# Dense product, norm, routing, experts, last norm and store as one program by blocks of four tiles

**Trace summary.** How to read it: one execution, slowest core, us unless ns; L and a number is a source line. 1 busy time by engine, 2 the same in 40 slices (tenths; PEclk the granted TensorE clock), 3 DMA queues, 4 the chain that set the end, 5 groups by cost and what they waited for, 6 DMA issues and landing times. The chain is left out here.

```text
span 2975.5 us, 58439 instructions
## 1 busy us (share of the span) xinstructions
PE 2632.8 (88%) x17111; PEld 1913.5 (64%) x17111; DVE 1777.5 (60%) x4324; ACT 1457.6 (49%) x4166; POOL 1034.2 (35%) x3026
## 2 busy tenths in 40 slices
PE   3899999999999999999999699957999952999995
PEld 3788888888888888888888455533333321555553
DVE  3676676667667677677667345535666657334435
ACT  1677777777777777677777312213554411111110
POOL 2465555556556566565556211110000002000001
PEclk7999999999999999999999799978999976999998
DMA  1111111111111111111211110002332203000000
GB/s 44 35 49 48 46 46 47 45 48 45 37 49 45 48 38 48 45 49 44 50 45 37 43 50 0 1 2 45 50 49 44 37 7 108 1 0 0 0 0 28
DMA packets 253738, 107.99 MB, mean 36 GB/s; under 512 B 119440, under 2 KB 245776, under 8 KB 253424
## 3 DMA queue, kind: packets, MB, share of 16 engines
q1 hardware_dynamic: 253424, 104.30, 14.9%
HBM read 63.68 MB, written 23.59 MB: 29 GB/s over the span
## 5 line engine op out<-in xcount | busy, mean ns | idle before, releaser
L1089 DVE SCALAR_TENSOR_TENSOR dr_conv<-PS,dr_cw,dr_conv 128x256 f32<-128x256 f32 x1185 | 571.9, 483 | 264.9 <-ACT dr_conv L935 234.6
L1227 PE MATMUL PS<-Xc,dr_Wp 128*128 128x262 f32 x1584 | 443.8, 403 | 38.7 <-DMA dr_cw<-in_conv_w 34.1
L1227 PEld LDWEIGHTS PS<-Xc,dr_Wp 128*128 128x128 f32 x1584 | 273.3, 192 | 76.1 <-DMA dr_cw<-in_conv_w 35.7
L2298 PE MATMUL PS<-XT,ex_W 128*128 x640 | 289.8, 597 | 30.7 <-PEq L2285 30.7
L935 ACT ACTIVATE dr_conv<-PS,dr_cw 128x256 f32<-128x256 f32 x395 | 191.9, 486 | 203.0 <-PE PS L1227 203.0
L839 POOL TENSOR_TENSOR dr_Dm<-dr_Db 32x14 f32<-32x14 f32 (+6 forms) x896 | 226.2, 252 | 92.1 <-DMA dr_Db<-dr_am 31.6
L843 POOL TENSOR_TENSOR dr_Db<-dr_Db,dr_Dm 32x14 f32<-32x14 f32 (+6 forms) x896 | 232.2, 259 | 71.0 <-POOL dr_Dm L839 0.2
L2092 DVE TENSOR_REDUCE at_mx<-PS 128x1 f32<-128x128 f32 (+7 forms) x256 | 180.6, 752 | 125.6 <-PE PS L1967 125.6
L2073 ACT ACTIVATE at_PT<-PS 128x512 f32<-128x512 f32 (+3 forms) x384 | 170.3, 489 | 170.2 <-PE PS L1994 132.9
L2298 PEld LDWEIGHTS PS<-XT,ex_W 128*128 128x128 f32 x640 | 122.6, 192 | 153.0 <-issue 149.1
L2327 ACT ACTIVATE ex_sg<-PS 128x512 f32<-128x512 f32 x80 | 47.8, 598 | 334.4 <-PE PS L2298 334.4
(11 more groups left out here) (261 smaller groups left out, 5862.2 us busy)
## 6 DMA issues: line engine op xcount, KB each, us to landing
dr_am<-dr_AM SPq DMA_DIRECT2D x64, 256.0 KB, 2.3
dr_Tm<-dr_t SPq DMA_DIRECT2D x64, 256.0 KB, 2.9
dr_Xm<-dr_x SPq DMA_DIRECT2D x64, 256.0 KB, 3.4
dr_Wp<-in_L_W_qkv SPq DMA_DIRECT2D x96, 64.0 KB, 1.9
at_qs<-at_QP SPq DMA_DIRECT2D x96, 64.0 KB
at_ks<-at_QP SPq DMA_DIRECT2D x96, 64.0 KB
ex_W<-in_w SPq DMA_DIRECT2D x1, 2560.0 KB, 15.8
dr_Wg<-in_L_W_ab SPq DMA_DIRECT2D x18, 128.0 KB, 2.8
```

What stands on the lines that cost most here:

```text
L1089: ins = nc.vector.scalar_tensor_tensor(out, src[:, :, j:j + P], cw[:, hh, kind, j:j + 1], out, ALU.mult, ALU.add)
L1227: last = nc.tensor.matmul(bank[i % 2][:, 0:B * CW].rearrange("p (b n) -> p b n", b=B), Wp[:, k, kind, hh, :], Xc[:, (c + 2) % NC, k, :, :] ...
L2298: last = nc.tensor.matmul(bk[:], w[:, k, e, :], XT[:, k, ds(n * 4 * P, 4 * P)], start=(k == 0), stop=(k == KD - 1))
```

**Old kernel.**

| | before |
|---|---|
| time, median of 3 runs | 2979.79 us (2978.72 to 2985.05) |
| the profiled execution: time | 2977.3 us |
| its span | 2975.5 us |
| TensorE (PE) busy in the span | 88% |
| VectorE (DVE) busy | 60% |
| ScalarE (ACT) busy | 49% |
| GpSimd (POOL) busy | 35% |
| mean granted TensorE clock | 0.949 |

**Computes.**

```python
x = x + norm(delta_rule_attention(norm(x)))
x = x + norm(quantized_ffn(norm(x)))
x = x + norm(softmax_attention(norm(x)))      # its end: out @ W_dense + b_dense
x = x + norm(moe(norm(x)))

# moe, with 16 experts of width 128, the best 4 of a token taken, and a shared one of width 512
probs = softmax(xt @ w_router)
top_w, top_i = top_k(probs, 4)
cw = scattered top_w / sum(top_w)
g = silu(einsum('td,edh->teh', xt, we1)) * einsum('td,edh->teh', xt, we3)
moe_out = einsum('teh,ehd->td', g * cw[:, :, None], we2)
shared = silu(xt @ ws1) * (xt @ ws3) @ ws2
out = shared / 5 + moe_out * 4 / 5
```

**Change tried.** All behind attention becomes one program, `dense_to_output`, written out for four blocks of four tiles instead of a loop. The dense product, norm, transposes and routing of the next block are put between the experts of a block, and so are the last norm and store of the block before. The routing weights are turned, written to DRAM and read back as rows broadcast to all partitions (`cwB`), and VectorE multiplies an expert's gated product by them in front of the down step, so that all 20 experts of a block add up in the same two banks, which ScalarE then takes out. The weights of dense, router and shared experts are loaded during the feed-forward stage, those of the routed ones in four groups behind attention. Two of the divisions by row sums are put into attention. To make room, the feed-forward stage has one weight buffer less and shares two others, and a block of memsets in front of attention becomes part of it.

```diff
-    DEPTH = 4
+    DEPTH = 3
...
+            if i >= self.DEPTH:
+                sp.wait_ge(self.made, i - self.DEPTH + 1)
...
+        hT = sums[:].rearrange("p k b t -> p (k b t)").rearrange("p (i n) -> p i n", i=IT)
...
+        n2 = BlockNorm(nc, tools, ctx, "n2", ident, half, X, plain, by_tiles, bank[6:8], n1.normed)
...
+                experts.load_shared(sp)
...
-                    n2.dve_norm_x(dve, r - 1)
+                    n2.dve_norm_x(dve, r - 1, n1.transposed, 4 * r + 2)
...
-        with nc.Block() as block:
-            @block.gpsimd
-            def _(pool):
-                nc.gpsimd.memset(zrow[:], 0.0).then_inc(rows_set, 1)
-                nc.gpsimd.memset(ks[0:MR, :, :, :], 1.0).then_inc(rows_set, 1)
-                nc.gpsimd.memset(Vu[:, :, :, :, AD:], 1.0).then_inc(rows_set, 1)
...
+                nc.gpsimd.memset(zrow[:], 0.0).then_inc(rows_set, 1)
+                nc.gpsimd.memset(ks[0:MR, 0, :, :], 1.0).then_inc(rows_set, 1)
+                nc.gpsimd.memset(ks[0:MR, 1:RQ, :, :], 1.0).then_inc(rows_set, 1)
+                nc.gpsimd.memset(Vu[:, :, :, :, AD:], 1.0).then_inc(rows_set, 1)
...
+                def divide_first(b):
+                    part = (slice(None), 0, b, slice(0, 2 * P))
+                    for i in range(2):
+                        dve.wait_ge(stored[i].sem, stored[i].after(3))
+                    nc.vector.reciprocal(sums[part], sums[part]).then_inc(inverted, 1)
+                    dve.wait_ge(inverted, b + 1)
+                    nc.vector.tensor_tensor(AOT[part], AOT[part], sums[part], ALU.mult)
...
+                    if s in (11, 12):
+                        divide_first(s - 11)
...
+def dense_to_output(nc, tools, bank, ident, half, X, XT, Yt, sums, out, weights):
...
+        n3 = BlockNorm(nc, tools, ctx, "n3", ident, half, X, plain, in_place, bank[6:8], depth=4)
+        n4 = BlockNorm(nc, tools, ctx, "n4", ident, half, X, plain, None, None)
...
+                def weights_of_block(n):
+                    sp.wait_ge(cwT_copied, n + 1)
+                    sp.dma_start(A_cw[n], cwT[:]).then_inc(cw_out, 16)
+                    sp.wait_ge(cw_out, 16 * (n + 1))
+
+                def weights_of_expert(n, e):
+                    i = E * n + e
+                    if i >= RING_CW:
+                        m, f = (i - RING_CW) // E, (i - RING_CW) % E
+                        sp.wait_ge(g_ready, NE * m + NSH + f + 1)
+                    sp.dma_start(cwB[:, i % RING_CW, :].rearrange("p (t n) -> p t n", t=4),
+                                 A_cw[n].rearrange("(t e) p -> e t p", e=E)[e].partition_broadcast(P)).then_inc(cw_in[i % RING_CW], 16)
...
+                for g in range(E // weights.GROUP):
+                    weights.load_group(sp, g)
+                for n in range(NBLK):
+                    weights_of_block(n)
+                    for e in range(E):
+                        weights_of_expert(n, e)
+                        if e == 6 and n > 0:
+                            store(n - 1)
+                store(NBLK - 1)
+                sp.wait_ge(stored, 16 * B * NBLK)
...
+                def dense(n):
+                    pe.wait_ge(divided, n + 1)
+                    for j in range(4):
+                        if j >= 2:
+                            pe.wait_ge(d_added, 4 * n + j - 1)
+                        elif n > 0:
+                            if j == 0:
+                                pe.wait_ge(cwT_copied, n)
+                            else:
+                                pe.wait_ge(logits_read, n)
+                        c, b = tile(n, j)
+                        for k in range(KD):
+                            last = nc.tensor.matmul(bank[6 + j % 2][:, 0:D], AOT[:, k, b, c * P:(c + 1) * P], weights.Wdn[:, k, :],
+                                                    start=(k == 0), stop=(k == KD - 1))
+                        last.then_inc(d_ready, 1)
...
+                def router(n):
+                    pe.wait_ge(n3.laid, 4 * n + 4)
+                    for k in range(KD):
+                        last = nc.tensor.matmul(bank[6][0:E, :].rearrange("e (b n) -> e b n", b=B), weights.Wr[:, k, :], block_of(k, n),
+                                                start=(k == 0), stop=(k == KD - 1))
...
+                def turn_cw(n):
+                    pe.wait_ge(cw_ready, n + 1)
+                    nc.tensor.transpose(bank[6][0:TE, 0:P], cw[:].rearrange("p t e -> p (t e)"), ident[:]).then_inc(cw_turned, 1)
...
                 def up(n, e):
...
+                    g = NE * n + e
+                    if e == 0:
+                        pe.wait_ge(n3.laid, 4 * n + 4)
+                    if n == 0 and e >= NSH and (e - NSH) % weights.GROUP == 0:
+                        pe.wait_ge(weights.group_loaded[(e - NSH) // weights.GROUP], weights.GROUP_LOADED)
+                    if g >= 2:
+                        pe.wait_ge(g_ready, g - 1)
+                    up_half(n, e, 0)
+                    if g == 0:
+                        turn_logits(0)
+                    up_half(n, e, 1).then_inc(h_ready, 1)
...
                 def down(n, e):
...
+                    g = NE * n + e
+                    pe.wait_ge(g_ready, g + 1)
...
+                        last = nc.tensor.matmul(bank[4 + j // 2][:, (j % 2) * D:(j % 2 + 1) * D], gT[:, e % 2, j * P:(j + 1) * P],
+                                                weights.down(e), start=(e == 0 and j % 2 == 0), stop=(e == NE - 1), skip_group_check=True)
...
+                dense(0)
+                n3.pe_turn(pe, 0, d_added, 2)
+                router(0)
+                up(0, 0)
+                for n in range(NBLK):
+                    more = n + 1 < NBLK
...
+                        elif more:
+                            up(n + 1, 0)
...
+                        if e == (2 if n == 0 else 0):
+                            turn_cw(n)
+                        if more and e == 6:
+                            dense(n + 1)
+                        if more and e == 12:
+                            n3.pe_turn(pe, n + 1, d_added, 4 * (n + 1) + 2)
+                        if more and e == 13:
+                            router(n + 1)
+                        if more and e == 14:
+                            turn_logits(n + 1)
...
+                def take_y(n):
+                    act.wait_ge(y_ready, NE * (n + 1))
+                    for i in range(2):
+                        last = nc.scalar.activation(Yt[:, 2 * n:2 * n + 2, i, :], bank[4 + i][:].rearrange("p (c d) -> p c d", c=2), ACT.Copy)
+                    last.then_inc(y_taken, 1)
...
+                        if e == 0 and n > 0:
+                            take_y(n - 1)
+                        if e == (3 if n == 0 else 1):
+                            copy_cw(n)
+                        if more and e == 12:
+                            n3.act_lay(act, n + 1)
+                        if more and e == 13:
+                            copy_logits(n + 1)
+                        if more and e == 15:
+                            exp_router(n + 1)
...
+                def divide(n, k, b, count):
+                    part = (slice(None), k, b, slice(n * 2 * P, (n + 1) * 2 * P))
+                    nc.vector.reciprocal(sums[part], sums[part]).then_inc(inverted, 1)
+                    dve.wait_ge(inverted, count)
+                    return nc.vector.tensor_tensor(AOT[part], AOT[part], sums[part], ALU.mult)
...
+                def route_compare(n, j):
+                    pf = pr[:, j:j + 1, :].broadcast_to([P, E, E])
+                    pe_ = pr[:, j, :].rearrange("p (e a) -> p e a", a=1).broadcast_to([P, E, E])
+                    nc.vector.tensor_tensor(above[:, j, :, :], pf, pe_, ALU.is_gt)
+                    last = nc.vector.tensor_tensor(equal[:, j, :, :], pf, pe_, ALU.is_equal)
...
                 def gated(n, e):
...
+                    if e < NSH:
+                        dve.wait_ge(silu, g + 1)
+                        nc.vector.scalar_tensor_tensor(to, p3, 1.0 / (TOPK + 1), sg[:, e % 2, :], ALU.mult, ALU.mult).then_inc(g_ready, 1)
...
+                    i = E * n + e - NSH
+                    dve.wait_ge(cw_in[i % RING_CW], 16 * (i // RING_CW + 1))
+                    dve.wait_ge(h_ready, g + 1)
+                    nc.vector.tensor_tensor(to, p3, cwB[:, i % RING_CW, :], ALU.mult).then_inc(weighed, 1)
+                    dve.wait_ge(weighed, i + 1)
+                    dve.wait_ge(silu, g + 1)
+                    nc.vector.tensor_tensor(to, to, sg[:, e % 2, :], ALU.mult).then_inc(g_ready, 1)
...
+                for b in range(B):
+                    last = divide(0, 1, b, b + 1)
+                last.then_inc(divided, 1)
...
+                route_max(0)
+                route_probs(0)
+                route_compare(0, 0)
+                route_compare(0, 1)
+                gated(0, 0)
+                route_compare(0, 2)
+                route_compare(0, 3)
+                route_ties(0)
```

(193 more changed lines are left out.)

318 lines of the change are left out of this document (125 added, 193 removed).

**After the run.** Run time went down by 2.9%.

| | before | after |
|---|---|---|
| time, median | 2982.42 us (4 runs, 2978.72 to 2985.86) | 2898.45 us (4 runs, 2891.67 to 2901.2) |
| profiled execution: time, span | 2977.3 us, 2975.5 us | 2896.3 us, 2894.4 us |
| mean granted TensorE clock | 0.949 | 0.96 |

The changed kernel is faster: the ratio is 0.9713, with a 95% interval of 0.9695 to 0.9732. That is 84 us by the medians and 81.1 us by the two spans.

A forecast was written before the change was run, and what follows sets the result against it. TensorE was taken as the bound from the first expert matmul on, 413 us for 80 experts. Savings of 113 us less 40 us paid back give 73 us, perhaps 5 us more: 2903 us, in 2875 to 2935 us.

The forecast's parts named there:

- The stretch in front of the experts: From attention's end to the first up matmul: 31 us forecast against 124 us, 93 us saved.
- the division's terms: Division left after attention, before the first expert: reciprocals fall from 26.2 us to 3.3 us, and products add 1 us.
- The stretch behind the experts: Last norm and store after the experts: forecast to shrink from 33 us to about 13 us, 20 us saved.
- What TensorE pays back: In the experts' stretch: time given back to moved TensorE work and to waiting, 40 us taken off the 113 us saved.
- moved matmuls: Three quarters of the dense product, transposes and router move into the experts' stretch, costing TensorE about 25 us.
- stalls: TensorE waits for the first block's routing and its DRAM trip, and around dense and transposes: 15 us.
- The waits of dense: TensorE waits around the dense product, priced within a 15 us allowance, without a size of their own.
- VectorE's queue: Among the experts: 2 to 3 us slack each; holding 64 routed experts back 2 us would add 128 us; slower 0.06.
- Attention's start: A barrier and memsets taken off the start of attention: perhaps 5 us more saved.
- the two large terms: Savings in front of the experts, 93 us, and in the tail behind them, 20 us.

**Why the prediction was right.**

The forecast was 2903 us, in 2875 to 2935 us; the kernel took 2898.45 us against 2982.42 us before. The main cause is that the dense product, norm and routing of three of four blocks, and the last norm of three, now run while TensorE works through the experts: the stretch in front of the experts fell from 125.1 to 32.0 us and the one behind them from 32.1 to 11.3 us, and the experts' own stretch grew by only 24.4 us. With the dense product, norm and routing of all four blocks put back in front of the experts, within the same single program, the kernel took 2990.8 us, no less than before the change. (About 29 us of that belong to a chain of routing steps that is longer than in the kernel before; without them it would still be over 60 us above the changed kernel.)

- **The stretch in front of the experts.** I forecast 31 us for 124 us, 93 us saved. It measured 32.0 us for 125.1 us, 93.1 us saved. Only the division's terms of the 31 us were written down, 3.3 us of reciprocals and 1 us of products; they measured two of 1.74 us and two of 0.42 us. The rest was a count without its terms, so it is confirmed as a whole and not step by step.
- **The stretch behind the experts.** I forecast about 13 us for 33 us, 20 us saved. It measured 11.3 us for 32.1 us, 20.9 us saved. With the last norm alone put back behind all experts, it measured 29.6 us, and the experts' stretch stayed at 440.1 us.
- **What TensorE pays back.** I forecast 25 us of moved matmuls and 15 us of stalls, 40 us in all. The experts' stretch grew by 24.4 us: TensorE was busy for 20.0 us more (435.75 for 415.76 us) and stalled for 4.2 us, 3.2 of them at the first routed expert and 1.0 at three transposes of tiles. So both terms were too high, the stalls by 11 us and the moved work by 5 us. Counted by groups the moved matmuls between 2480 and 2880 us come to 22.4 us (dense 10.8, router 5.7, transposes of tiles 3.9, of logits 1.2, of routing weights 0.8); neighbouring groups overlap, so their sum is above what the stretch grew by. Of dense I had moved three quarters of the 17.9 us that it took in front of the experts, 13.4 us, where the mean granted clock was 0.64; among the experts, at 1.00, it took 10.8 us. The waits of dense that I had priced did not show.
- **VectorE's queue.** I gave it 2 to 3 us of slack per expert and saw in it the strongest way to lose, 128 us. It did not bind. With the routing weights applied behind the down step, where VectorE was busy for 258 us of the experts' stretch in place of 194 us, the kernel took 2895.7 us, so there was room for more than the change put there. This also tells what the change's second half is worth: within what these runs resolve, applying the weights in front of the last product neither makes nor costs time.
- **Attention's start.** I allowed 5 us for a barrier and memsets taken away there; the stretch from the feed-forward stage's last value product to attention's first score product on TensorE fell from 22.8 to 15.3 us, 7.5 us. No run undid this alone.
- **What the sum left out.** Two divisions by row sums moved into attention, where I took them for free. Each (a reciprocal of 1.74 us and a product of 0.42 us) stands on VectorE between the last row maximum of a head and the splitting of the maxima for the next, on attention's own chain: a head with one took 24.67 us, one without 23.21 us, which is 2.9 us for both (TensorE waited 5.1 us in attention for that splitting, in place of 2.3 us). Another 1.9 us is in attention's second head, which took 24.48 us at a granted clock of 0.78 in place of 22.61 us at 0.94. Together these are the 4.8 us by which attention grew, and all three other kernels with this code show the same steps. The feed-forward stage grew by 5.9 us. Cut at the same matmuls, 1.8 us is its first block, where 1.7 us is one new wait of TensorE for a product of VectorE; 1.7 us each are two places behind an idle 2.49 us, where the same matmuls took 10.43 us at a granted clock of 0.84 in place of 8.74 us at 1.00; and 0.7 us is the last group of query products, at 0.84 in place of 0.88. No run undid the stage's changes alone, so which of them brings the wait and the lower clock stays open.
- **Not the change.** In the profiled executions the first layer's attention, whose code is the same, ended 5.3 us later after the change. In the other three kernels, with that code too, it ended between 1690.7 and 1701.4 us, so this is spread between executions.
- **How near the sum is by luck.** The stages that I priced came out 19 us better than forecast (the moved work by 5 us, the stalls by 11 us, attention's start by 2.5 us, the last stretch by 0.9 us), and 16 us that I had not priced went the other way (10.7 us in attention and the feed-forward stage, 5.3 us of spread). The mechanism and the two large terms were right; that the time was right to 5 us is a cancellation.

**What to carry to other kernels.**

Where phases stand behind barriers and one engine bounds only the last of them, cut the tiles into blocks and let the other engines prepare the next block while the bound engine works. What is won can be estimated beforehand: the whole idle stretch, less one block's chain, less the bound engine's own share of the moved work. That share comes back, here as 20.0 us, and it is best priced at the clock of the stage that it moves into. Work put into a stage that looks idle on average (two divisions of 2.16 us in attention, where VectorE was busy for about 12 of 20 us) is only free where it doesn't stand between two links of that stage's chain; here each cost 1.46 us.

**What the runs showed of the hardware.**

Reading one expert's routing weights back from DRAM, broadcast to 128 partitions, took far longer than ordinary writes and reads of the same size in the first layer, and transfers beside it were slow too. In the page of the changed kernel, the issues of DMA transfers (count, KB each, median us to landing); the first row is a write to DRAM, the second an ordinary read:

```profile
dr_am<-dr_AM SPq DMA_DIRECT2D x64, 256.0 KB, 2.3
dr_Tm<-dr_t SPq DMA_DIRECT2D x64, 256.0 KB, 2.9
...
do_cwB<-do_cw_rows SPq DMA_DIRECT2D x64, 256.0 KB, 8.2
```

The write to DRAM ahead of it (32 KB) landed in 1.8 us. The first broadcast was issued at 2465.0 us and VectorE's wait for it ended at 2473.2 us, which is the 3.2 us stall of TensorE; up to four broadcasts were in flight then and later, so how long one takes alone stays open. The output's stores of 256 KB show the sharing: in the changed kernel, where six of the eight are issued between broadcasts, they landed in 2.2 to 9.3 us, median 7.8 us. In the kernel with the routing weights applied behind the down step, which has the same stores and no broadcasts, they took 2.2 to 2.5 us. Loads of 256 KB of expert weights, issued several at a time, took 5.4 and 7.4 us (medians).

The Trainium skill (DMA: Bandwidth & Descriptors, Anatomy of one DMA) fits a transfer of the GpSimd path by 2.0 us and its bytes at 436 GB/s; an estimate by that page is 2.6 us for 256 KB. The transfers here are issued by SyncE. The 2.3 and 2.9 us of the first two rows are near the estimate, the 8.2 us of the broadcasts are not, and here the measurement decides.

The granted clock fell for a moment in a stretch that had kept it before. Windows of the changed kernel in the feed-forward stage, and two groups of matmuls in its timeline:

```profile
1800.00:1820.00 20.00, 17.51 (x51) 10.54 (x50) 14.73 (x32) 3.91 (x7) 4.86 (x5) 0.91 0.00 0
...
1880.00:1900.00 20.00, 17.45 (x75) 14.65 (x76) 6.47 (x15) 2.59 (x6) 0.00 (x0) 0.91 0.00 1
```

```profile
1813.97 3.21 PE L1637 MATMUL PS<-at_Wv,XT 128*128 128x256 f32 x8 [2.49 <-DVE Yt L1768]
...
1881.71 2.69 PE L1637 MATMUL PS<-at_Wv,XT 128*128 128x256 f32 x8 [2.49 <-DVE Yt L1768]
```

And the first of the two in the kernel before:

```profile
1806.76 1.99 PE L1630 MATMUL PS<-at_Wv,XT 128*128 128x256 f32 x8 [2.49 <-DVE Yt L1761]
```

The same eight matmuls, behind the same idle 2.49 us, took 1.99 us at both places in the kernel before, where the windows around them show 1.00; 0.91 is a mean of the levels of 2.4 and 1.2 GHz. With the matmuls that follow, each fall cost 1.7 us. In two of the other kernels with this code one of the two groups took 1.99 us and the other 3.16 or 3.38 us; in the third both were slow. So whether the clock falls at one of these places differs between executions of the same code, and 1.7 to 3.4 us of a comparison hang on it. That the kernel before shows none rests on one traced execution.
